# Moving rows of the gate, up and down products read from the last column to the first

### What is the reference?

```python
x = x + (einsum('btc,oc->bto', x, W_base) + b_base + lora * SCALING)
# rw = softmax(cond_8); the top 2 of 8 experts, weights w normalized
def _gemma_mlp(x, gate_w, up_w, down_w):
    g = jnp.einsum('bsh,hi->bsi', x, gate_w)
    u = jnp.einsum('bsh,hi->bsi', x, up_w)
    return jnp.einsum('bsi,ih->bsh', jax.nn.gelu(g, approximate=True) * u, down_w)
# out = sum over the two chosen experts of w * _gemma_mlp(x, expert) + _gemma_mlp(x, shared)
x = x + out
```

### What does the change do?

The gate and up products read `x1_hi` and `x1_lo` with a step of minus one column, and so do the down products with `hid_hi` and `hid_lo`. Gate, up and hidden values thus lie in PSUM and SBUF with their columns in reversed order, within one item for routed steps and over both items for shared ones; the down products turn them back. The first step of the first pair, which works one item at a time, writes its halves in swapped places. A reversed view can't start at a register's address here as the forward one did, and TensorE's loop over the middle pairs becomes a Python loop, so its code is unrolled; the loops of the other engines stay. The number and sizes of the matmuls, their order and the waits are those of before.

```diff
+        def flip(it):
+            return (it + 1) % 2 if isinstance(it, int) else (it + 1) & 1
+
+        def x1_chunk_back(tile, it, i, k):
+            back = tile[:, ::-1]
+            return back[:, cols(flip(it) * (ITEMS * IC) + (ITEMS * KH - 1 - i * KH - k) * T, T)]
+
+        def x1_pair_back(tile, it, k):
+            v = tile[:, ::-1].rearrange("p (n t) -> p n t", t=T)
+            start = flip(it) * (ITEMS * KH) + (KH - 1 - k)
+            if isinstance(start, int):
+                return v[:, start:start + (ITEMS - 1) * KH + 1:KH, :]
+            return v[:, bass.DynSlice(start, ITEMS, KH), :]
+
+        def hid_back(tile, s, start, n):
+            end = start - 1 if start else None
+            return tile[:, s % HB, start + n - 1:end:-1]
...
-                        (0, slice(0, PT), lambda k: (x1_pair(x1_hi, it, k), x1_pair(x1_lo, it, k)))]
+                        (0, slice(0, PT), lambda k: (x1_pair_back(x1_hi, it, k), x1_pair_back(x1_lo, it, k)))]
...
-                     lambda k: (x1_chunk(x1_hi, it, i, k), x1_chunk(x1_lo, it, i, k))) for c in range(QC)]
+                     lambda k: (x1_chunk_back(x1_hi, it, i, k), x1_chunk_back(x1_lo, it, i, k))) for c in range(QC)]
...
-                            ins = product(ps[0][:, i * T:(i + 1) * T], (s_hi[:, 0, w], s_lo[:, 0, w]),
-                                          (x1_chunk(x1_hi, 0, i, k), x1_chunk(x1_lo, 0, i, k)), k == 0, k == KH - 1)
+                            ins = product(ps[0][:, (ITEMS - 1 - i) * T:(ITEMS - i) * T], (s_hi[:, 0, w], s_lo[:, 0, w]),
+                                          (x1_chunk_back(x1_hi, 0, i, k), x1_chunk_back(x1_lo, 0, i, k)), k == 0, k == KH - 1)
...
-                        h = slice(c * width, (c + 1) * width)
                         ins = product(out_ps[m][:, at:at + width], (hi[:, w], lo[:, w]),
-                                      (hid_hi[:, s % HB, h], hid_lo[:, s % HB, h]), s == 0,
+                                      (hid_back(hid_hi, s, c * width, width), hid_back(hid_lo, s, c * width, width)), s == 0,
...
-            with pe.Fori(1, PAIRS - 1) as it:
+            for it in range(1, PAIRS - 1):
                 pair(it)
```

### What did one profiled run look like?

The page is one execution under the profiler, slowest core; times in us unless marked ns, Lnnn a source line. Parts: engine busy times, 40 slices in busy tenths (PEclk is TensorE's granted clock), DMA queues, the critical chain, the costliest instruction groups (busy, mean ns, idle before and its releaser), DMA issues.

```text
span 433.0 us, 8037 instructions
## 1 busy us (share of the span) xinstructions
PE 422.3 (98%) x3054; PEld 395.0 (91%) x3054; DVE 282.7 (65%) x369; ACT 230.1 (53%) x302; POOL 4.9 (1%) x9
## 2 busy tenths in 40 slices
PE   6899999999999999999999999999999999999995
PEld 4899999999999999999999999999999999999995
DVE  6898684876667476576567847477656656665552
ACT  5686574555556445464545645346554544555431
POOL 3100000000000000000000000000000000000000
PEclk9999999999999999999999999999999999999999
DMA  4774442283444344124545323424334444332001
GB/s 156 309 254 164 180 182 88 97 324 117 156 137 152 127 145 147 66 81 148 195 145 173 103 99 110 145 81 145 136 100 149 167 146 147 95 124 74 2 0 50
DMA packets 14077, 58.62 MB, mean 135 GB/s; under 512 B 1377, under 2 KB 3681, under 8 KB 14049
## 3 DMA queue, kind: packets, MB, share of 16 engines
q1 hardware_dynamic: 14048, 58.24, 38.7%
HBM read 56.14 MB, written 2.10 MB: 134 GB/s over the span
## 4 chain that ended last, share of the span: by engine, by line
PE 96%; DVE 1%; DMA 1%; ACT 0%; issue 0%; SPq 0%
PE out_ps L528 10%; PE out_ps L527 10%; PE gate_ps L526 10%; PE out_ps L526 10%; PE gate_ps L527 10%; PE gate_ps L528 10%; PE up_ps L527 10%; PE up_ps L526 10%; PE up_ps L528 10%; PE l_ps L526 1%; PE l_ps L527 1%; PE l_ps L528 1%; DMA x_in<-x 1%; DVE x L420 0%; DVE prob L366 0%
## 5 line engine op out<-in xcount | busy, mean ns | idle before, releaser
L387 DVE TENSOR_TENSOR w_lo<-w_raw,w_hi 128x1536 fp32r<-128x1536 f32 x64 | 112.2, 1753 | 4.8 <-ACT w_hi L289 4.7
L296 ACT ACTIVATE gelu<-gate_ps 128x512 f32<-128x512 f32 x96 | 57.2, 596 | 102.0 <-PE gate_ps L528 102.0
L289 ACT ACTIVATE w_hi<-w_raw 128x1536 fp32r<-128x1536 f32 x64 | 94.7, 1480 | 0.1
L459 DVE SCALAR_TENSOR_TENSOR hid<-gelu,route_w,up_ps 128x512 f32<-128x512 f32 x64 | 47.8, 746 | 71.3 <-PE up_ps L528 45.3
L308 ACT ACTIVATE hid_hi<-hid 128x512 fp32r<-128x512 f32 x96 | 60.6, 631 | 61.4 <-DVE hid L456 43.2
L387 DVE TENSOR_TENSOR hid_lo<-hid,hid_hi 128x512 fp32r<-128x512 f32 x96 | 66.0, 687 | 19.0 <-ACT hid_hi L308 19.0
L528 PE MATMUL out_ps<-hid_hi,w_hi 128*128 128x256 f32 x256 | 72.2, 282 | 0.0
L527 PE MATMUL out_ps<-hid_lo,w_hi 128*128 128x256 f32 x256 | 72.0, 281 | 0.0
L526 PE MATMUL out_ps<-hid_hi,w_lo 128*128 128x256 f32 x256 | 72.0, 281 | 0.0
L526 PE MATMUL gate_ps<-x_hi,w_lo 128*128 128x256 f32 (+1 forms) x256 | 71.4, 279 | 0.1
L527 PE MATMUL gate_ps<-x_lo,w_hi 128*128 128x256 f32 (+1 forms) x256 | 71.1, 278 | 0.0
(11 more groups left out here) (78 smaller groups left out, 616.4 us busy)
## 6 DMA issues: line engine op xcount, KB each, us to landing
w_raw<-experts SPq DMA_DIRECT2D x64, 768.0 KB, 4.4
s_raw<-shared SPq DMA_DIRECT2D x8, 384.0 KB, 3.2
x_in<-x SPq DMA_DIRECT2D x4, 512.0 KB, 4.8
outT<-y SPq DMA_DIRECT2D x8, 256.0 KB, 2.9
small_in<-small SPq DMA_DIRECT2D x1, 293.0 KB, 2.8
base<-base_wT SPq DMA_DIRECT2D x1, 256.0 KB, 4.3
```

The source lines that it names most:

```text
L289: nc.scalar.activation(w_hi[:, r % SPLIT, :], w_raw[:, r % RAW, :], ACT.Copy).then_inc(w_hi_done, 1)
L296: nc.scalar.activation(gelu[:, s % 2, :], gate_ps[s % 2][:], ACT.Gelu_apprx_tanh) \
L387: return nc.vector.tensor_tensor(out, value, hi.bitcast(F32), ALU.subtract)
L459: ins = nc.vector.scalar_tensor_tensor(hid[:, s % 2, :], gelu[:, s % 2, :], w, up_ps[s % 2][:], ALU.mult, ALU.mult)
```

### How long did it take before?

| | before |
|---|---|
| time, median of 3 runs | 435.23 us (435.11 to 435.3) |
| span of the profiled execution | 433.0 us |
| TensorE matmul busy | 422.3 us (98%), 3054 instructions |
| TensorE weight load busy | 395.0 us (91%) |
| VectorE busy | 282.7 us (65%) |
| ScalarE busy | 230.1 us (53%) |
| DMA | 58.62 MB, mean 135 GB/s |

### Faster or slower?

New time over old: 1.0144, so slower.

The changed kernel took 441.81 us (median of 4 runs, 441.14 to 442.49) beside 435.26 us before (435.11 to 435.45). The ratio is 1.0144 with a 95% interval of 1.0119 to 1.017: 6.5 us slower.

What follows compares the result with a forecast made beforehand. The prediction took TensorE, busy 422.3 of 433.0 us, to set the end almost alone. It summed 435.2 us + 0 (unrolling) + 0 (backward reading) = 435.2 us, range 431 to 443 us.

Steps and rivals of the forecast that it cites:

- TensorE alone sets the end: Whole kernel: TensorE busy 422.3 of 433.0 us, 96% of the chain of waits its own; feeding engines and DMA have slack.
- unrolling the middle loop costs nothing: TensorE's loop over the middle two pairs: unrolling put at 0 us, extra code coming over nearly empty queues.
- another order of addresses could move the time either way by some 5 us: Matmul operand reads: a different address order may shift the few per cent on top; a fifth of 25 us, 5 us.
- the term for backward reading: Reversed reads in nearly every product: elements stay adjacent, four bytes apart, so the stream likeliest keeps its pace, 0 us.
- the 6 to 9% above one column per cycle: Products of 512 and 256 columns: time on top of one column per cycle at 2.4 GHz, some 25 us over the kernel.
- The way to the other side that the prediction named: Some 2900 products: five nanoseconds each for backward reading, 14 us, giving 449 us; chance of slower overall 0.32.

### Why was the prediction wrong?

The prediction was no change, 435.2 us; the kernel took 441.8 us beside 435.3 us.

That TensorE alone sets the end held. It is busy for 98% of the span before and after, and 5.75 of the 6.5 us are found again in its pace. VectorE's and ScalarE's busy times stayed within 0.2 us.

That unrolling the middle loop costs nothing held. Unrolled alone, with every row read forward, the kernel took 435.24 us beside 435.62 us (ratio 0.9999, 0.9974 to 1.0023).

The measured time lies inside the stated range, 431 to 443 us, and the prediction had said that another order of addresses could move the time either way by some 5 us. It didn't say which way, and its sum didn't hold it.

The step that failed is the term for backward reading, "the stream keeps its pace backwards: 0 us". The trace after has 5.75 us more between the gate products of the first step and the last matmul, and 5.3 us of it in the 1536 gate and up matmuls of 256 columns: their starts lay 115.1 ns (gate) and 113.5 ns (up) apart before, and 117.8 ns after. The prediction had named what was at stake, the 6 to 9% above one column per cycle (over the whole trace 6 to 11%, some 31 us and not 25), which differed from kind to kind; it put 0 on it. The differences were the signal. Down matmuls of 256 columns stood at 119 ns and gate and up ones at 114 ns in the same trace, on the same sizes: one kind already ran well and the other did not, and there are 1536 of the first and 768 of the second, so a disturbance of both had more to lose than to win. (That is hindsight: nothing in that trace says that reading backward would bring both to one pace.)

The main cause of the slower time: forward, the gate and up rows lay at a place in their memory where matmuls of 256 columns run at 113 ns, and reading backward loses that. (Place stands here for the offset: the start of the rows less that of the weights, modulo 512 bytes. It was 192 bytes for the gate and up rows and 0 for the down rows.) When those rows alone were moved by 320 bytes, still read forward, their matmuls went to 120.0 ns and the kernel to 444.8 us. When instead the down rows were moved by 192 bytes, onto the offset of the gate and up rows, their matmuls went from 118.7 to 113.8 ns and the kernel to 432.0 us. Read backward, with all rows at offset 0 the kernel took 442.4 us, and with all at offset 192 it took 441.1 us, with 118.3 and 117.8 ns: nearly one pace at both, between the two forward ones. So backward reading is not slower at every place: at offset 0 its matmuls of 256 columns lay 118.3 ns apart against 120.0 ns forward, though the kernels' times (442.4 and 444.8 us) have intervals that overlap. The change made the distance of each of the 1536 matmuls at the good place 3.5 ns longer in the mean, 5.3 us, and gave the 768 down ones of 256 columns, which lay badly, only 0.4 ns each, 0.3 us. The 192 down ones of 512 columns took 4 ns more each, 0.8 us.

The way to the other side that the prediction named, a fixed price for each backward read, did not occur. Gate and up matmuls of 512 columns stayed at 233 ns (233.3 before, 233.4 after), and with the gate and up rows alone read backward (which leaves the output's columns reversed) the kernel took 444.4 us, more than with all rows backward. In that run the same gate and up instructions, on the same addresses, lay 119.8 ns apart and not 117.8, so the pace also hangs on what ran just ahead of them.

The Trainium skill, "SBUF — State Buffer", section "Door 1: The DMA port swizzle", says that consecutive accesses within one 16-byte line keep full bandwidth. Four-byte elements read backward still come four to such a line, and by that rule alone nothing would change; the kernel took 6.5 us more, and the measurement decides. The Trainium skill, "TensorE: Matmul & The Clock Gate", section "Back-to-back issue gap", gives 262 cycles as the isolated gap of a matmul of 256 columns at the high clock, by which an estimate is 109 ns. No kind here reaches it: the best is 113.3 ns, the worst 120.0 ns.

What stays open: why a place is good. The runs moved rows and never the weights, so they don't separate the offset to the weights from the address of the rows. They tried two offsets, so they don't show that 512 bytes is the length after which the effect repeats either. One observation speaks for the offset to the weights: the LoRA matmuls, whose rows and weights both begin at 480 modulo 512 bytes (offset 0, but the address of the good gate rows), don't run at 113 ns. With the down rows moved they are 120 ns apart in ten of twelve distances, and before the change 112 to 121 ns, 118 ns in the mean. Other differences between those products are not ruled out, and a cause inside the chip, such as weights and rows being fetched at once from the same part of the memory, is a guess that no run here tests. How the pace hangs on the products ahead is open too: the down rows alone were never read backward.

### What carries over to other kernels?

Where TensorE never waits, compare the distances between starts of matmuls of one size across operands. If they differ by 5%, the slower ones may want nothing but other addresses: here a pad of 192 bytes ahead of the down rows brought the kernel from 435.6 to 432.0 us (ratio 0.9929, 0.9899 to 0.996), with no other change than that the output buffer behind them moved along. The other way round, any edit that moves buffers, or turns the direction of reading, can move such a kernel: moves of a few hundred bytes gave 432.0 and 444.8 us here. Keep the allocation fixed when something else is tested, and check what else the pads move.

### What did the hardware show that was not expected?

- The pace of a float32r matmul with its own weight load depends on where its rows lie. 256 columns, forward: 120.0 ns at offset 0 and 113.3 ns at offset 192 bytes in steady runs. At 2.4 GHz that is 288 and 272 cycles, 32 and 16 above the number of columns.
- For 512 columns the order is reversed. The last three down matmuls of a shared step lay 226 to 227 ns apart at offset 0 before the change, and all of them averaged 232.7 ns once they were moved to offset 192. With the gate and up rows moved to offset 0, read forward, their matmuls of 512 columns mostly went from 233 to 227 ns. A pad that suits one size costs the other a little.
- Backward, the distances take turns in a fixed pattern, (119.5, 115.5, 118.4) ns for the three matmuls of a gate or up product in the changed kernel, repeated through the step and in all pairs.
- Equal gate and up instructions on equal addresses, all read backward, ran at 119.8 ns behind down products that were read forward and at 117.8 ns behind down products that were read backward.
